# Head blocks in two halves, routing one instruction at a time, expert weights in eight parts, a shorter first clearing

## The chip, the core and the metric

The kernel runs on one core of a Trainium2 chip. TensorE (PE) does matmuls and transposes, VectorE (DVE), ScalarE (ACT) and GpSimd (POOL) the element work, and SyncE (SP) issues most transfers. Each engine runs its own instruction list in order, and semaphores are the only thing that orders one engine against another. The metric is the device time of one execution in microseconds.

## The reference

One post-norm transformer layer in float32: attention, then a mixture of eight experts of which each token uses two.

```python
x = _layernorm(x + attention(x))          # x: 16 batches, 256 tokens, 128 features; 16 heads of 8, rope, causal
logits = einsum('bsd,de->bse', x, Wg)     # 8 experts
top_vals, top_idx = top_k(softmax(logits), 2)
scores = onehot(top_idx) * top_vals / sum(top_vals)
h = relu(einsum('ebsd,edh->ebsh', x * mask, W1) + b1)      # hidden 256
y = einsum('ebsh,ehd->ebsd', h, W2) + b2
out = _layernorm(x + sum_e(y * scores_e))
```

## The kernel before

All work is placed on a hand-written time axis of beats. A batch has a frame of 288 beats, a pair of batches 576, and the expert layer has a frame of 512 beats per pair of batches, which starts before the last attention batch has ended. Tables (`BY_PAIR`, `BY_BATCH`, `BY_CHUNK`, `EXPERT_LAYER`) give the beat of each step; every engine walks through all beats and issues what is due on it. So the beats fix the order on each engine and on the SP queue, and semaphores fix the times. Where two steps are due in one beat, the order is that of the engine's `at_beat`.

Float32 matmuls are done as three fp32r products (high by high, low by high, high by low). For that each operand is split in a high part (a rounding copy on ACT) and a low part (a subtraction on DVE or POOL).

Attention for a pair `p` of batches: `load_x`, `split_x` (ACT) and `low_x` (POOL) give the split input; `project` (PE) makes q and k, `term` (DVE) and `rotate` apply the rope, `high_qk` (ACT) and `low_qk` split them again. The results lie in `parts`. `expand` then copies them by twelve transfers (`block_rows(p, k)`, k = 0 to 11, 128 KB each) into `spread`, where each head has a block of 32 partitions, as PE wants it; three transfers belong to each of four groups g of heads. `spread` has two buffers, used by even and odd pairs. In pair 0, SP issues transfers 0 to 5 and ACT 6 to 11 (`expand_first`); later SP issues all.

For each batch, `attend` runs six steps m. Each computes scores twice: once for the row maxima (`ps_max`, L532 writes the causal mask first, L554 adds the products), and, eight steps later, for the exponentials (`ps_score`, L574). Steps 0 and 1 use head groups 0 and 1, steps 2 and 3 groups 2 and 3, steps 4 and 5 all groups. `take_max` (DVE, L917) reduces the maxima, `turn_max` (PE) and `copy_max` (ACT) turn them, and `set_max` (SP, four transfers) writes them into a spare row of the head blocks, so that the second product subtracts them. `exponent` (ACT, L768), `cut` (POOL, L1153), `times_v` (PE, L608), normalisation, output projection, residual and layer norm follow.

PE starts the first step of a pair only when all twelve transfers have landed (`spread_set`). On SP the order in each pair is: `set_max` of the pair's forerunner's first batch (beat 338 of that batch), the twelve transfers (beats 386 to 510 of it), later `load_tokens` and the next `load_x`. Transfer 0 also waits until the buffer's old scores have been used (`scores_full`).

Before the first beat POOL clears both buffers of `spread` (L1181) and both of `v_aug` (L1184), and SP writes a row of ones into both buffers of `spread` by eight small transfers from a scratch row (L447). The expert weights (two transfers of 1 MB, `load_w`) are issued with `load_x(1)`; they land in `probs`, and are split in one go by `split_w`: two ACT copies (L813, L814) and two DVE subtractions (L1077, L1078), each of 128 x 2048. The first `exponent` waits for it, since it overwrites `probs`.

The two best experts are found by `routing(c)` on DVE for eight batches at a time: 18 small instructions in one beat (L979 to L1016) with one exponential on ACT between (`routing_exp`), for c = 0 in the middle of batch 11's attention, for c = 1 in the first pair of the expert layer. The expert layer (`hidden`, `relu`, `hidden_high`, `hidden_low` L1026, `add_unit`, `scale_y`, `add_y`) runs over eight pairs of batches, 16 units each.

Of the kernel before, what the change touches and what calls it, by code (L numbers as in the profile page):

```python
# [14 lines left out]
P = 128  # L15
# [37 lines left out]
    set_max=338,  # L53
# [7 lines left out]
    copy_logits=1150,  # L61
# [4 lines left out]
FIRST_BY_SP = 6  # L66
# [4 lines left out]
BY_CHUNK = dict(save_scores=380, turn_scores=340, routing_exp=14, copy_scores=360, routing=4)  # L71
# [36 lines left out]
for name, step in BY_CHUNK.items():  # L108
    AT[name] = {(hi - 1) * FRAME + BY_BATCH["copy_logits"] + step: [(c, 0)] for c, (_, hi) in enumerate(CHUNKS)}

# [48 lines left out]
def layer(nc, xT_in, x, wqkv, b4, bv, wo, bo, wg, w1, b1, w2, b2, rope, mask, ident, score_rows, out):  # L159
    with ExitStack() as ctx:  # L160
# [104 lines left out]
        w1_all = reuse(probs, 0, (UNITS, P))  # L265
        w2_all = reuse(probs, UNITS * P, (UNITS, D))
        wqkv_sb = reuse(probs, 2 * UNITS * P, (NW,))
        mask_sb = reuse(probs, 2 * UNITS * P + NW, (P,))
        bv_all = reuse(probs, 2 * UNITS * P + NW + P, (P,))
        ones = reuse(probs, 2 * UNITS * P + NW + 2 * P, (PAIR,))[0:4]  # L270
# [16 lines left out]
        zeroed = sem("zeroed")  # L287
        ones_set = sem("ones_set")
# [15 lines left out]
        spread_set = [sem("spread_set0"), sem("spread_set1")]  # L304
# [67 lines left out]
        def _(sp):  # L372
# [14 lines left out]
            def load_w():  # L387
                sp.dma_start(w1_all.rearrange("p (e t) q -> p e (t q)", t=HT), w1.rearrange("e d h -> d e h")
                             ).then_inc(w_loaded, 16)
                sp.dma_start(w2_all, w2.rearrange("e (t p) d -> p (e t) d", p=P)).then_inc(w_loaded, 16)  # L390
# [52 lines left out]
            sp.wait_ge(zeroed, 3)  # L443
            for i in range(2):
                for g in range(GROUPS):
                    dst = spread[ROWS - 1:P:ROWS, i, 1, g, :]
                    sp.dma_start(dst.bitcast(F32), ones).then_inc(ones_set, 16)  # L447

            def at_beat(beat):
                for p, _ in due("load_x", beat):  # L450
                    if p:
                        load_x(p)
                    if p == 1:
                        load_w()
                for p, k in due("expand", beat):
                    if p or k < FIRST_BY_SP:
                        expand(p, k)
# [16 lines left out]
        def _(pe):  # L474
# [37 lines left out]
            def attend(s):  # L512
# [4 lines left out]
                if maxima:  # L517
# [4 lines left out]
                    if m == 0 and n % 2 == 0:  # L522
                        pe.wait_ge(spread_set[n // 2 % 2], 12 * 16 * (n // 4 + 1))
# [12 lines left out]
                if score:  # L536
                    if ms == 0:
                        pe.wait_ge(max_set[ns % 2], GROUPS * 16 * (ns // 2 + 1))
                        if ns < 4:
                            pe.wait_ge(ones_set, 16 * 2 * GROUPS)  # L540
# [114 lines left out]
            def hidden(p, i):  # L655
                u = p * UNITS + i
                if i == 0:
                    pe.wait_ge(x1_split, p + 1)
                    if p == 0:
                        pe.wait_ge(w_split, 1)  # L660
# [64 lines left out]
        def _(act):  # L725
# [14 lines left out]
            def high_qk(p, w):  # L740
                i = p % 2
                act.wait_ge(rot_ready, 2 * p + w + 1)
                if p:
                    act.wait_ge(spread_set[1 - i], 12 * 16 * ((p - 1) // 2 + 1))
                act.activation(parts[:, 1 + w, :], rot[:, w, :], ACT.Copy).then_inc(high_ready, 1)

            def copy_v(p):
                filled(act, "values", p, 0)
                if p >= 2:
                    act.wait_ge(pv_full, 2 * p - 2)  # L750
                bank = bank_of("values", p, 0)
# [9 lines left out]
            def exponent(s):  # L761
# [4 lines left out]
                if s == 0:  # L766
                    act.wait_ge(w_split, 1)
# [22 lines left out]
            def copy_x1(n):  # L790
                copy_pass(x1T[:, n * SEQ:(n + 1) * SEQ], SEQ, ("turn_x1", n, 0))
# [8 lines left out]
            def expand_first():  # L800
                act.wait_ge(low_ready, 2)
                for k in range(FIRST_BY_SP, 12):
                    dst, src = block_rows(0, k)
                    act.dma_start(dst, src).then_inc(spread_set[0], 16)
# [6 lines left out]
            def split_w():  # L811
                act.wait_ge(w_loaded, 32)
                act.activation(w1_high[:], w1_all, ACT.Copy)  # L813
                act.activation(w2_high[:], w2_all, ACT.Copy).then_inc(w_high, 1)  # L814
# [31 lines left out]
            act.wait_ge(zeroed, 1)  # L846
# [4 lines left out]
            def at_beat(beat):  # L851
# [6 lines left out]
                for p, w in due("high_qk", beat):  # L858
# [3 lines left out]
                    if p == 1 and w == 1:  # L862
                        split_w()
# [28 lines left out]
        def _(dve):  # L892
# [71 lines left out]
            def routing(c):  # L964
# [3 lines left out]
                base = c * 11  # L968

                def done(k):  # L970
                    dve.wait_ge(route_step, base + k)

                ranks = rank[:].unsqueeze(1).to_broadcast(shape)
# [4 lines left out]
                emptied(dve, "route", hi - 1, 0)  # L978
                dve.tensor_reduce(out=r_top[:], in_=rows, axis=AXIS.X, op=ALU.max).then_inc(route_step, 1)  # L979
                done(1)  # L980
                dve.tensor_tensor(r_a[:], rows, spread_over(r_top), ALU.subtract).then_inc(route_shifted, 1)
                dve.wait_ge(route_exp, c + 1)
                dve.tensor_reduce(out=r_top[:], in_=r_exp[:], axis=AXIS.X, op=ALU.max).then_inc(route_step, 1)
                done(2)

                dve.tensor_tensor(r_a[:], r_exp[:], spread_over(r_top), ALU.is_equal).then_inc(route_step, 1)
                done(3)
# [273 lines left out]
```

## Time and profile before

| | us |
|---|---|
| median of 3 runs | 543.11 (541.93 to 543.95) |
| the profiled execution | 546.83 |
| its span, first to last instruction | 545.1 |
| busy in the span: PE / DVE / ACT / POOL | 451.0 / 375.8 / 323.6 / 264.7 |
| mean granted clock of PE, 1 is full | 0.889 |

Busy shares are means over stages with different limits: start, eight pairs of attention, expert layer. The profiled execution took 1.7 us more than its span, and 3.7 us more than the median of the runs.

### The profile page before, as it was taken

Reading aid. Unit: us, or ns where it says so; the run is one execution under the profiler, and the core shown is the slowest. Engines: PE = TensorE matmul, PEld = TensorE weight load, DVE = VectorE, ACT = ScalarE, POOL = GpSimd, SP = SyncE. Lnnn points to the kernel's source line nnn. Section 1 sums busy time; section 2 is a strip of 40 time slices with the busy share of each in tenths; the row PEclk is TensorE's granted clock in tenths of the full one; section 3 lists DMA queues with packets and bytes.
Section 4 is the critical chain, followed back from the end, with each engine's and each line's share of the span. In section 5 each row is a group of like instructions: output and inputs, shape, how many; then the busy total and the mean of one; then the engine's idle time right before and its main releaser. Section 6 shows DMA issues by size and latency. Waiting matters only on the chain.

```text
span 545.1 us, 9671 instructions
## 1 busy us (share of the span) xinstructions
PE 451.0 (83%) x3524; PEld 305.7 (56%) x3524; DVE 375.8 (69%) x709; ACT 323.6 (59%) x531; POOL 264.7 (49%) x239
## 2 busy tenths in 40 slices
PE   0472889998989985999788999698988989898982
PEld 0341555564555653656454667566766767676761
DVE  0445556876877768587575138788889897979883
ACT  2103334665664745456365557477888888888881
POOL 9011245665664745357334305245645465555553
PEclk9866577999998989799688589799999999999996
DMA  3920322214141320402300802313433424243200
GB/s 88 273 74 0 92 67 49 72 41 118 41 118 41 76 65 1 117 17 72 79 2 7 151 2 55 58 44 117 98 97 79 96 77 112 86 110 96 84 19 20
DMA packets 30271, 39.71 MB, mean 73 GB/s; under 512 B 3824, under 2 KB 14064, under 8 KB 30224
## 3 DMA queue, kind: packets, MB, share of 16 engines
q1 hardware_dynamic: 29744, 38.30, 27.8%
q10 hardware_dynamic: 480, 0.79, 0.5%
q8 instruction: 28, 0.46, 0.4%
q14 instruction: 19, 0.16, 0.1%
HBM read 23.94 MB, written 2.23 MB: 48 GB/s over the span
## 4 chain that ended last, share of the span: by engine, by line
PE 43%; DVE 15%; POOL 10%; issue 10%; ACT 9%; SPq 9%; DMA 3%; ACTq 1%; POOLq 0%; DVEq 0%
PE ps_pv L608 8%; SPq L398 7%; PE ps_max L554 6%; POOL probs L1171 4%; PE ps_max L532 4%; DVE spread L1026 4%; DMA spread<-parts 3%; PE ps_score L485 3%; PE ps_pass L482 3%; PE ps_max L485 2%; PE ps_pass L485 2%; PE ps_max L487 2%; DVE row_max L917 2%; PE ps_max L486 2%; PE ps_score L486 2%
## 5 line engine op out<-in xcount | busy, mean ns | idle before, releaser
L917 DVE TENSOR_REDUCE row_max<-ps_max 128x2 f32<-128x512 f32 (+1 forms) x192 | 126.3, 686 | 59.8 <-PE ps_max L554 59.7
L768 ACT ACTIVATE probs<-ps_score 128x1024 f32<-128x1024 f32 x96 | 98.2, 1023 | 100.6 <-PE ps_score L574 100.3
L1026 DVE TENSOR_TENSOR spread<-probs,spread 128x512 fp32r<-128x512 f32 x128 | 112.9, 893 | 29.1 <-ACT spread L836 28.6
L1153 POOL TENSOR_SCALAR_AFFINE_SELECT probs<-probs 128x512 f32<-128x512 f32 (+1 forms) x96 | 75.8, 794 | 117.3 <-ACT probs L768 117.2
L1171 POOL TENSOR_TENSOR probs<-probs 128x512 f32<-128x512 f32 x56 | 87.7, 1566 | 84.4 <-DVE probs L1038 84.4
L829 ACT ACTIVATE probs<-ps_max,b_sb 128x512 f32<-128x512 f32 x128 | 88.1, 688 | 39.7 <-PE ps_max L487 38.3
L532 PE MATMUL ps_max<-mask_bf,ident_bf 128*128 128x256 bf16 (+1 forms) x192 | 54.2, 346 | 38.9 <-DVE row_max L917 21.8
L836 ACT ACTIVATE spread<-probs 128x512 fp32r<-128x512 f32 x128 | 79.8, 624 | 0.0
L485 PE MATMUL ps_score<-spread,w_high 128*128 128x512 f32 x128 | 54.8, 428 | 19.3 <-DVE spread L1026 18.3
L608 PE MATMUL ps_pv<-probs,v_aug 128*32 128x256 f32 (+1 forms) x1024 | 60.7, 375 | 3.9 <-POOL probs L1153 3.8
L574 PE MATMUL ps_score<-spread 32*128 32x256 f32 (+1 forms) x512 | 59.9, 336 | 2.1 <-ACT probs L768 2.1
L554 PE MATMUL ps_max<-spread 31*128 31x128 f32 (+1 forms) x512 | 59.7, 335 | 2.1 <-ACT probs L768 1.4
L554 PEld LDWEIGHTS ps_max<-spread 31*128 31x128 f32 x512 | 40.3, 207 | 29.8 <-ACT probs L768 17.6
L485 PE MATMUL ps_max<-xT_high,w_high 128*128 128x512 f32 x128 | 52.3, 409 | 0.0
L532 PEld LDWEIGHTS ps_max<-mask_bf,ident_bf 128*128 128x128 bf16 x192 | 15.7, 102 | 64.1 <-DVE row_max L917 31.0
L486 PE MATMUL ps_score<-spread,w_low 128*128 128x512 f32 x128 | 51.0, 399 | 0.0
L487 PE MATMUL ps_max<-xT_low,w_high 128*128 128x512 f32 x128 | 51.0, 398 | 0.0
L486 PE MATMUL ps_max<-xT_high,w_low 128*128 128x512 f32 x128 | 51.0, 398 | 0.0
L487 PE MATMUL ps_score<-spread,w_high 128*128 128x512 f32 x128 | 50.9, 398 | 0.0
L1038 DVE SCALAR_TENSOR_TENSOR probs<-ps_score,b_sb,early 128x512 f32<-128x512 f32 x64 | 47.4, 741 | 0.8 <-PE ps_score L487 0.8
L608 PEld LDWEIGHTS ps_pv<-probs,v_aug 128*32 128x32 f32 x1024 | 31.4, 123 | 28.4 <-issue 11.2
L485 PEld LDWEIGHTS ps_score<-spread,w_high 128*128 128x128 f32 x128 | 24.3, 190 | 38.1 <-DVE spread L1026 34.0
(111 smaller groups left out, 688.8 us busy)
## 6 DMA issues: line engine op xcount, KB each, us to landing
early<-score_rows SPq DMA_DIRECT2D x32, 512.0 KB, 4.9
spread<-parts SPq DMA_DIRECT2D x90, 128.0 KB, 2.7
early<-in_xT SPq DMA_DIRECT2D x8, 256.0 KB, 3.1
x_bo<-in_x SPq DMA_DIRECT2D x8, 256.0 KB, 3.0
out<-probs SPq DMA_DIRECT2D x8, 256.0 KB, 5.2
probs<-in_w SPq DMA_DIRECT2D x1, 1024.0 KB, 5.8
spread<-neg_max SPq DMA_DIRECT2D x64, 4.0 KB
spread<-parts ACTq DMA_DIRECT2D x6, 128.0 KB, 3.7
```

What stands on the lines that cost most here:

```text
L485: pe.matmul(dst, w_high, rows_high, start=start, stop=False)
L486: pe.matmul(dst, w_low, rows_high, start=False, stop=False)
L487: return pe.matmul(dst, w_high, rows_low, start=False, stop=stop)
L532: pe.matmul(dst, ident_bf[:], mask_bf[:].unsqueeze(1).to_broadcast([P, count, P]), start=True, stop=False, skip_group_check=True)
L554: mm = pe.matmul(ps_max[:, bank, i * width:(i + 1) * width], spread[rows, n // 2 % 2, 0, g, qs], spread[rows, n // 2 % 2, 1, g, keys], sta ...
L608: last = pe.matmul(dst, v, rows, start=(i == 0 and part == 0), stop=(i == 1 and part == 1), skip_group_check=True)
L768: act.activation(probs[:, n % 2, m * 2 * BANK:(m + 1) * 2 * BANK], ps_score[:].rearrange("p a b -> p (a b)"), ACT.Exp, scale=SCALE).then_i ...
L829: act.activation(hid[:, u % HIDS, :], ps_hid[u % 3], ACT.Relu, bias=b1_sb[:, i:i + 1]).then_inc(hid_ready, 1)
L836: act.activation(hid_high[:, u % HIDS, :], hid[:, u % HIDS, :], ACT.Copy).then_inc(hid_high_ready, 1)
L917: dve.tensor_reduce(out=dst, in_=ps_max[:, bank, :].rearrange("p (g q) -> p g q", q=q), axis=AXIS.X, op=ALU.max).then_inc(max_read[bank], 1)
L1026: dve.tensor_tensor(hid_low[:, u % HIDS, :], hid[:, u % HIDS, :], hid_high[:, u % HIDS, :].bitcast(F32), ALU.subtract).then_inc(hid_split, 1)
L1171: pool.tensor_tensor(z2T[:, p % 2, :], before, y_scaled[:, n % 2, :], ALU.add).then_inc(y_added, 1)
```

## The change

- **Clearing.** POOL now clears at the start only a small constant. DVE clears the first buffer of `spread` (zeros for the query half, ones for the key half) as its first work. POOL clears `v_aug` and the second buffer right after `low_x(0)`. Since the key half is set to one in whole and the transfers overwrite all but the spare rows, the eight transfers of ones and PE's wait for them go.
- **Head blocks in two halves.** Transfers 0 to 5 (groups 0 and 1) and 6 to 11 count on semaphores of their own. PE waits for the first half at step 0 and for the second at step 2. The first half may be issued two score steps earlier than the second as far as `scores_full` goes. In pair 0, ACT issues the odd transfers and SP the even ones. The beats of `expand` and `set_max` stay.
- **Expert weights in eight parts.** They land in the second half of `x1T` (a place for one of the two at a time). W1 is loaded at beat 370 of batch 0, W2 at beat 370 of batch 5 after SP has waited for the split of W1. ACT rounds one part (128 x 512) at beat 230 of each of batches 2 to 9, DVE subtracts at beat 250. The first `exponent` waits no longer for the split; `copy_x1(8)` waits for all of it.
- **Routing.** The 18 DVE instructions are issued 16 beats apart, at beats 4, 20, ... 276 after `copy_logits` of the last batch of the chunk. `routing_exp` stays at beat 14, `turn_scores` at 340.

```diff
-    set_max=338,
+    set_max=338, load_w=370,
...
+    high_w=230,
...
+    copy_logits=1150, low_w=250,
...
-FIRST_BY_SP = 6
+FIRST_BY_ACT = (1, 3, 5, 7, 9, 11)
+W_PARTS = 4
+W_SPLIT = 2
+W_LOAD = (0, 5)
...
-BY_CHUNK = dict(save_scores=380, turn_scores=340, routing_exp=14, copy_scores=360, routing=4)
+BY_CHUNK = dict(save_scores=380, turn_scores=340, routing_exp=14, copy_scores=360,
+                routing=tuple(4 + 16 * k for k in range(18)))
...
-        w1_all = reuse(probs, 0, (UNITS, P))
-        w2_all = reuse(probs, UNITS * P, (UNITS, D))
...
+        w_raw = reuse(x1T, BATCHES * SEQ // 2, (UNITS, P))
...
             def expand(p, k):
                 if k == 0:
                     sp.wait_ge(low_ready, 2 * p + 2)
-                    if p >= 2:
-                        sp.wait_ge(scores_full, STEPS * (2 * p - 2))
+                    if p < 2:
+                        sp.wait_ge(spread_cleared[p], 2)
+                if p >= 2 and k % 6 == 0:
+                    sp.wait_ge(scores_full, STEPS * (2 * p - 2) - (2 if k == 0 else 0))
                 dst, src = block_rows(p, k)
-                sp.dma_start(dst, src).then_inc(spread_set[p % 2], 16)
+                sp.dma_start(dst, src).then_inc(spread_set[p % 2][k // 6], 16)
...
-            sp.wait_ge(zeroed, 3)
-            for i in range(2):
-                for g in range(GROUPS):
-                    dst = spread[ROWS - 1:P:ROWS, i, 1, g, :]
-                    sp.dma_start(dst.bitcast(F32), ones).then_inc(ones_set, 16)
...
+            def load_w(k):
+                if k == 0:
+                    src, dst = w1.rearrange("e d h -> d e h"), w_raw.rearrange("p (e t) q -> p e (t q)", t=HT)
+                else:
+                    sp.wait_ge(w_split, W_PARTS)
+                    src, dst = w2.rearrange("e (t p) d -> p (e t) d", p=P), w_raw
+                sp.dma_start(dst, src).then_inc(w_loaded, 16)
...
-                    if m == 0 and n % 2 == 0:
-                        pe.wait_ge(spread_set[n // 2 % 2], 12 * 16 * (n // 4 + 1))
+                    if m in (0, 2) and n % 2 == 0:
+                        pe.wait_ge(spread_set[n // 2 % 2][m // 2], 6 * 16 * (n // 4 + 1))
...
             def copy_x1(n):
+                if n == BATCHES // 2:
+                    act.wait_ge(w_split, 2 * W_PARTS)
...
+            def high_w(k):
+                part = slice(k % W_PARTS * UNITS // W_PARTS, (k % W_PARTS + 1) * UNITS // W_PARTS)
+                act.wait_ge(w_loaded, 16 * (k // W_PARTS + 1))
+                act.activation((w1_high, w2_high)[k // W_PARTS][:, part, :], w_raw[:, part, :], ACT.Copy).then_inc(w_high, 1)
...
-            act.wait_ge(zeroed, 1)
+            act.wait_ge(neg_half_set, 1)
...
+            dve.memset(spread[:, 0, 0].bitcast(F32), 0.0).then_inc(spread_cleared[0], 1)
+            dve.memset(spread[:, 0, 1].bitcast(F32), 1.0).then_inc(spread_cleared[0], 1)
             dve.wait_ge(wqkv_high_ready, 1)
...
+            def low_w(k):
+                part = slice(k % W_PARTS * UNITS // W_PARTS, (k % W_PARTS + 1) * UNITS // W_PARTS)
+                dve.wait_ge(w_high, k + 1)
+                dve.tensor_tensor((w1_low, w2_low)[k // W_PARTS][:, part, :], w_raw[:, part, :],
+                                  (w1_high, w2_high)[k // W_PARTS][:, part, :].bitcast(F32), ALU.subtract).then_inc(w_split, 1)
...
-            pool.memset(spread[:].bitcast(F32), 0.0).then_inc(zeroed, 1)
...
                 for p, _ in due("low_x", beat):
                     low_x(p)
+                    if p == 0:
+                        clear(0)
+                        clear(1)
```

`clear(i)` holds POOL's memsets of `v_aug` buffer i and, for i = 1, of the second `spread` buffer. `routing(c, k)` holds instruction k of the 18, with the waits that it had.

## Rows read from the trace of the kernel before

**Rows 1.** Windows: us, busy PE, PEld, DVE, ACT, POOL (count), clock, DMA share, GB/s
```profile
30.18:70.60 40.42, 26.31 (x139) 15.27 (x139) 22.61 (x30) 10.33 (x11) 10.09 (x10) 0.58 0.18 44
...
102.53:131.07 28.54, 26.94 (x342) 16.90 (x339) 22.70 (x49) 18.49 (x29) 18.20 (x20) 1.00 0.27 69
...
132.72:163.82 31.10, 28.23 (x341) 17.76 (x341) 22.72 (x48) 18.32 (x28) 18.21 (x20) 0.95 0.27 70
...
194.92:233.15 38.23, 30.95 (x341) 19.84 (x341) 27.40 (x64) 17.31 (x27) 17.06 (x19) 0.82 0.21 50
...
369.00:394.40 25.40, 23.60 (x101) 18.00 (x100) 21.89 (x36) 20.65 (x38) 14.19 (x10) 1.00 0.43 111
```

**Rows 2.** Waits: who waited for whom, us in total, times, longest
```profile
PE ps_max L532 <- DMA spread<-parts: 16.1, 6, 7.9
```

**Rows 3.** Timeline of the start: start, us, what, idle before
```profile
1.29 6.92 POOL L1181 MEMSET spread<- 128x8192 f32 x1
...
5.09 0.61 ACT L738 ACTIVATE xT_high<-early 128x512 fp32r<-128x512 f32 x1
...
12.20 1.26 POOL L1124 TENSOR_TENSOR xT_low<-early,xT_high 128x512 fp32r<-128x512 f32 x1
...
13.51 0.79 PE L485 MATMUL ps_pass<-xT_high,wqkv_high 128*128 128x512 f32 x1 [13.51 <-POOL xT_low L1124]
```

**Rows 4.** Timeline of the first head blocks, and a window ahead of them
```profile
21.55 4.60 SPq L398 DMA_DIRECT2D spread<-parts  x6
...
30.18 0.61 PE L532 MATMUL ps_max<-mask_bf,ident_bf 128*128 128x256 bf16 x2 [7.91 <-DMA spread<-parts]
...
13.51:21.55 8.04, 6.43 (x24) 4.69 (x24) 5.52 (x9) 1.89 (x3) 1.28 (x1) 1.00 1.00 296
```

**Rows 5.** Timeline at the split of the expert weights
```profile
47.14 2.29 DVE L1077 TENSOR_TENSOR w_low<-probs,w_high 128x2048 fp32r<-128x2048 f32 x1 [5.69 <-ACT w_high L814]
...
52.30 1.21 PE L532 MATMUL ps_max<-mask_bf,ident_bf 128*128 128x512 bf16 x2 [10.46 <-DVE row_max L917]
```

**Rows 6.** Timeline of SP's queue and of PE at pair 3
```profile
119.69 2.15 SPq L405 DMA_DIRECT2D spread<-neg_max  x4
121.94 8.56 SPq L398 DMA_DIRECT2D spread<-parts  x12
...
132.72 0.39 PE L532 MATMUL ps_max<-mask_bf,ident_bf 128*128 128x256 bf16 x2 [1.66 <-DMA spread<-parts]
...
140.83 0.39 PE L532 MATMUL ps_max<-mask_bf,ident_bf 128*128 128x256 bf16 x2
```

**Rows 7.** Issues of the page: count, KB each, median us from issue to landing
```profile
spread<-parts SPq DMA_DIRECT2D x90, 128.0 KB, 2.7
...
probs<-in_w SPq DMA_DIRECT2D x1, 1024.0 KB, 5.8
```

**Rows 8.** Windows in which PE's granted clock is low (columns as in the first group)
```profile
133.50:137.00 3.50, 3.50 (x20) 2.13 (x17) 2.51 (x4) 1.67 (x3) 0.64 (x1) 0.51 0.03 7
...
218.80:225.50 6.70, 6.64 (x49) 5.25 (x53) 2.99 (x10) 1.03 (x1) 0.95 (x2) 0.50 0.37 83
...
346.40:352.50 6.10, 6.03 (x15) 4.78 (x16) 4.82 (x6) 1.65 (x3) 2.93 (x2) 0.54 0.21 39
```

**Rows 9.** Timeline of DVE's routing and of PE after it, both chunks
```profile
211.53 0.27 DVE L979 TENSOR_REDUCE r_top<-logits 128x16 f32<-128x128 f32 x1
211.83 1.16 DVE L981 TENSOR_TENSOR r_a<-logits,r_top 128x128 f32<-128x128 f32 x1
...
217.91 0.29 DVE L1016 TENSOR_TENSOR score<-r_hot,r_top 128x128 f32<-128x128 f32 x1
...
218.86 0.39 PE L532 MATMUL ps_max<-mask_bf,ident_bf 128*128 128x256 bf16 x1 [6.62 <-DVE row_max L917]
...
346.47 0.80 PE L485 MATMUL ps_score<-spread,w_high 128*128 128x512 f32 x1 [4.46 <-DVE spread L1026]
```

**Rows 10.** Costliest groups: count, busy, mean ns of one, idle before
```profile
L1026 DVE TENSOR_TENSOR spread<-probs,spread 128x512 fp32r<-128x512 f32 x128 | 112.9, 893 | 29.1 <-ACT spread L836 28.6
```

More of the change, by code:

```diff
@@ L108 @@
 for name, step in BY_CHUNK.items():
-    AT[name] = {(hi - 1) * FRAME + BY_BATCH["copy_logits"] + step: [(c, 0)] for c, (_, hi) in enumerate(CHUNKS)}
+    AT[name] = beats(step, (CHUNKS[1][1] - CHUNKS[0][1]) * FRAME, len(CHUNKS),
+                     (CHUNKS[0][1] - 1) * FRAME + BY_BATCH["copy_logits"])
 FIRST = min(min(at) for at in AT.values())
@@ L303, in layer @@
         low_ready = sem("low_ready")
-        spread_set = [sem("spread_set0"), sem("spread_set1")]
+        spread_set = [[sem(f"spread_set{i}{half}") for half in range(2)] for i in range(2)]
         max_full = [sem("max_full0"), sem("max_full1"), sem("max_full2")]
@@ L452, in at_beat @@
                         load_x(p)
-                    if p == 1:
-                        load_w()
+                for n, _ in due("load_w", beat):
+                    if n in W_LOAD:
+                        load_w(W_LOAD.index(n))
                 for p, k in due("expand", beat):
-                    if p or k < FIRST_BY_SP:
+                    if p or k not in FIRST_BY_ACT:
                         expand(p, k)
@@ L743, in high_qk @@
                 if p:
-                    act.wait_ge(spread_set[1 - i], 12 * 16 * ((p - 1) // 2 + 1))
+                    for half in range(2):
+                        act.wait_ge(spread_set[1 - i][half], 6 * 16 * ((p - 1) // 2 + 1))
                 act.activation(parts[:, 1 + w, :], rot[:, w, :], ACT.Copy).then_inc(high_ready, 1)
@@ L801, in expand_first @@
                 act.wait_ge(low_ready, 2)
[L802 removed]
+                act.wait_ge(spread_cleared[0], 2)
+                for k in FIRST_BY_ACT:
                     dst, src = block_rows(0, k)
[L804 removed]
+                    act.dma_start(dst, src).then_inc(spread_set[0][k // 6], 16)
             def setup_mask():
@@ L861, in at_beat @@
                         expand_first()
-                    if p == 1 and w == 1:
-                        split_w()
+                for n, _ in due("high_w", beat):
+                    if 0 <= n - W_SPLIT < 2 * W_PARTS:
+                        high_w(n - W_SPLIT)
                 for p, _ in due("copy_v", beat):
@@ L980, in routing @@
[L980 to L987, printed above, removed]
-                dve.tensor_tensor(r_a[:], r_a[:], ranks, ALU.mult).then_inc(route_step, 1)
@@ L1093, in at_beat @@
                         add_bv()
-                    if p == 1 and k == 3:
-                        split_w()
+                for n, _ in due("low_w", beat):
+                    if 0 <= n - W_SPLIT < 2 * W_PARTS:
+                        low_w(n - W_SPLIT)
                 for n, _ in due("normalise", beat):
@@ L1103, in at_beat @@
                     copy_logits(n)
-                for c, _ in due("routing", beat):
-                    routing(c)
+                for c, k in due("routing", beat):
+                    routing(c, k)
                 for p, _ in due("low_x1", beat):
```

141 lines of the change are left out of this document (78 added, 63 removed).

## The prediction

> **What bounds the kernel now.** I first cut the span into windows, one per pair of batches [rows 1]. The reader is to see three kinds of stage. The first pair takes 40.4 us with PE busy for 26.3 and its clock at 0.58 on the mean. The stretch 102.5 to 131.1 is a pair that nothing disturbs: 28.5 us, clock 1.00, PE busy 26.9, DVE 22.7. The pairs beside it need 31.1 at 0.95, and that of the first routing 38.2 at 0.82. So in attention PE is the bound, as long as nothing stops it; what is to be won is what stops it. The second view, the waits, names the stops: PE's wait for the head blocks, 16.1 us in six, the longest 7.9, so (16.1 - 7.9) / 5 = 1.64 for each of the others [rows 2]. The third, the timeline, gives the single holes: 13.5 us before the first matmul [rows 3], 10.5 at the weights' split [rows 5], 6.6 and 4.5 at the two routings [rows 9]. The fourth, windows after such holes, shows that each hole is paid twice: PE's clock is at its lower level (1.2 GHz) for 3.5 us after a wait of 1.66, and for 6 to 7 us after the routings [rows 8]. Work at half clock takes twice as long, so 3.5 us of it cost 1.75 at most; I take 1.6, since the windows are not at 0.50 throughout.
>
> **The change, part by part.**
>
> *Clearing.* PE's first matmul waited for low_x on POOL, which stood behind 6.92 us of clearing and more. Its input, the rounded x, was ready at 5.09 + 0.61 = 5.70 [rows 3]. With POOL free it starts there and lasts 1.26, so PE starts at about 7.0 instead of 13.51: **-6.5**. DVE's own clearing, 2 x 2048 columns, is no operation of this trace. Its nearest row is POOL's 8192 columns in 6.92 [rows 3]: half of that is 3.5 us, from below it is nothing, from above I allow twice POOL's price, 6.9. It begins near 0.8 and stands ahead of the split of the projection weights, which waits for an ACT copy that ends at about 5.1, where the next one begins; the cover is therefore 4.3 us, and at the upper bound PE starts about 2 us later. I take 3.5, hidden. The Trainium skill (VectorE: DVE Perf Modes, Zero memsets can be issued as uint32) gives one cycle per element; by an estimate from its 0.96 GHz that is 4.3 us, and the term would be the same. No memset on DVE is in this trace. POOL's moved clearing costs (4096 + 4224) / 8192 x 6.92 = 7.0 us behind low_x(0), until about 14; low_x(1) is queued behind it and is wanted only after the first head blocks, copy_v(0) after the first part of it. Nothing waits. SP loses eight issues there, and load_x(1) moves up with it.
>
> *First head blocks.* From issue to PE's start it took 30.18 - 21.55 = 8.6 us [rows 4]. Ahead of them two weight transfers of 1 MB kept the queues at full share and 296 GB/s [rows 4]. Both are gone, and PE needs half of the twelve, three issues on each queue at 4.60 / 6 = 0.77, then a landing of 2.7 [rows 4, 7]: 5.0. Bounds: 4.4 with faster issue, 8.6 if nothing is gained. I take 5.2: **-3.4**.
>
> *Weights' split.* DVE waited 5.69 for ACT's two copies and subtracted for twice 2.29; PE lost 10.46 [rows 5]. All of it leaves the first pair: **-10.4**. It comes back as eight parts, one in each of batches 2 to 9. DVE's price for a part lies between 2.29 / 4 = 0.57 [rows 5] and the 0.89 of an equal subtraction in the expert layer [rows 10], ACT's is like it in size. DVE idles 28.5 - 22.7 = 5.8 us in a pair [rows 1], PE's waits are not tied to DVE's sum, and the beats 230 and 250 lie where maxima and exponentials are closest. Between nothing and 8 x 0.89 = 7 I take **+2**.
>
> *Where the loads go.* W1 is now on SP between set_max(0) and the twelve transfers of pair 1: one more issue and 1 MB in front, 3.5 us at 296 GB/s [rows 4]. Half of it lies beside the issue of the six. Pair 1's wait of 1.64 can thus shrink to nothing or grow by 3; I take **-0.6**. W2 holds SP until W1 is split; behind it stand load_tokens and a load_x, both needed much later. ACT waits for it in batch 6, about 8 us after its issue by the beats; it lands 5.8 after its issue [rows 7], so I charge nothing, 2 us at worst.
>
> *Halves.* SP is what is late: set_max starts at 119.69, the twelve issues run from 121.94 to 130.50, and PE goes on at 132.72 after 1.66 [rows 6]. The sixth issue ends at about 121.94 + 6 x 0.71 = 126.2 and lands 2.7 later, at 128.9, 2.1 us before PE comes (131.06). The second half lands as before, at 132.7, and its first reader is step 2, at 140.83 [rows 6]: still early by about 5 when PE runs at full clock. The softer wait on scores_full gains nothing: SP is behind set_max then. Four waits besides those of pairs 0 and 1: 4 x 1.64 = **-6.6**; and the low clock behind each: 4 x 1.6 = **-6.4**, bounded by 0 (other waits pull the clock down as well) and by 8. The next thing to be late is DVE's maxima, which the undisturbed pair of 28.5 contains.
>
> A rule of the Trainium skill speaks against this part: DMA: Bandwidth & Descriptors, Issuing engines are not separate DMA queues, says that transfers of all issuing engines share the same 16 DMA engines and interleave. If the twelve so mix, the first half would land with the second, and the terms of this part would be nothing. The issues 0.71 apart against a landing of 2.7 [rows 6, 7] speak for landing in order.
>
> *Routing, batches 0 to 7.* The burst runs from 211.53 to 218.20, PE waits 6.62 [rows 9] and then has 6.7 us at half clock [rows 8], worth 3.2: 9.8 leave. What comes back: 18 instructions, 6.7 us on DVE, in a batch where DVE idles 5.8 / 2 = 2.9 [rows 1], so 3.8 at least if DVE becomes the bound there. One routing instruction took 1.16 instead of 0.29 [rows 9] with POOL at work; the subtractions of the expert layer show the same as a mean of 0.89 [rows 10]. About twelve of the 18 read two operands from SBUF and will now run beside POOL's cuts; I add 0.1 for each: 4.9 in all. **-4.9**, between -9.8 and 0.
>
> The Trainium skill (SBUF — State Buffer, SBUF: two separate sides) names a mechanism: DVE and POOL share a port pair as an exclusive lock, which a DVE instruction with two SBUF inputs contends for against a POOL one that reads SBUF. The 1.16 agrees. It speaks against the spreading, since in the burst POOL mostly stood still.
>
> *Routing, batches 8 to 15.* PE's wait is 4.46, and 6.1 us at half clock [rows 8, 9] are worth 2.9: 7.4 leave. A pair of the expert layer has DVE busy 21.9 of 25.4 [rows 1]; the 272 beats of the spread routing are 13.5 us, with 1.9 idle. 5.3 of instructions come back less that: **-4.0**, between -7.4 and +1.
>
> *Clock of the first two pairs.* With the hole of 10.5 gone, part of the half-clock stretch in the first pair goes too [rows 1]: **-2**, between 0 and -6.
>
> **Sum.** 6.5 + 3.4 + 10.4 + 0.6 + 6.6 + 6.4 + 4.9 + 4.0 + 2 - 2 = 42.8. The profiled execution took 546.8 and the median is 543.1, so 504 by the one and 500 by the other. I forecast **502**.
>
> **Rivals.**
>
> (a) *DVE, with POOL in its way, takes the routing's gain.* For it: the 1.16 and the 0.89 [rows 9, 10]. Against: 2.9 us of idle DVE in the batch. The two routing terms vanish: 502 + 9 = 511.
>
> (b) *The freed pairs meet the next bound*, exponentials and maxima lengthened by the weight parts. For it: DVE 22.7 of 28.5, ACT 18.5 [rows 1]. Against: the undisturbed pair itself. Half clock and waits stay half, the parts cost 7: 502 + 6.5 + 5 = 514.
>
> (c) *The first half lands no earlier* (above): 502 + 13 + 1.7 = 517.
>
> (d) *Slower: TensorE stays at its low clock through attention*, as in the first pair [rows 1], because routing and parts turn a few long holes into many short ones. A 31.1 us pair would grow by up to 24, since its 28 us of work double but for what is hidden. It decides when two pairs more than before run so: 2 x 24 = 48 beats the 43 gained. For it: 0.58 in the first pair with PE busy 65%. Against: the later pairs at 0.95 to 1.00, which have short waits already. All six: some 645.
>
> **From these to the numbers.** Forecast 0.60, own range 492 to 510; (a) 0.15, (b) 0.12, (c) 0.06, (d) 0.03; more than forecast (first pairs at full clock, no charge for parts or routing: 502 - 6 - 2 - 9 = 485) 0.04. Half a per cent, 2.7 us, is what a measurement can tell from no change. All but (d) are faster by more; I leave 0.01 for no change, slower 0.03, faster 0.96. The range 488 to 519 takes in (a) to (c) and the bounds of single terms, and leaves (d) and the extreme of the last case out.
>
> **What would show it.** In the new profile: first matmul near 7, first L532 near 20; no wait of PE for L1077's successor; first L532 of pairs 2 to 5 and 7 without a wait on the head blocks and with clock 1.00 behind them; pairs at 28.5 to 29.5; no hole in the pair of the first routing, but a length of 32 to 34; expert pairs still 25.4. Wrong would be: pairs that stay at 31, low clock behind step 2 (second half late), ACT waiting for W2 in batch 6, PE waiting longer at pair 1 than 1.6.

## The result, and the profile after

The changed kernel takes 517.66 us (median of four runs, 516.46 to 518.47) against 542.63 for the kernel before in the same comparison: a ratio of 0.9535 [0.9508, 0.9563]. 25.0 us were gained of some 43: the time lies inside the wide range of 488 to 519, but outside the forecast's own of 492 to 510.

The profiled execution took 517.81 us, its span 516.1. The start, from the timeline (start, us, what, idle before):

```profile
1.30 1.76 DVE L1111 MEMSET spread<- 128x2048 f32 x1 [1.30 <-PEq L1289]
...
5.16 0.82 DVE L1114 TENSOR_TENSOR wqkv_low<-probs,wqkv_high 128x640 fp32r<-128x640 f32 x1
5.73 1.38 POOL L1158 TENSOR_TENSOR xT_low<-early,xT_high 128x512 fp32r<-128x512 f32 x1 [4.66 <-ACT xT_high L745]
...
7.16 0.79 PE L494 MATMUL ps_pass<-xT_high,wqkv_high 128*128 128x512 f32 x1 [7.16 <-POOL xT_low L1158]
...
14.15 2.35 DVE L1096 TENSOR_TENSOR parts<-early,parts 128x512 fp32r<-128x512 f32 x2
...
14.59 1.36 POOL L1158 TENSOR_TENSOR xT_low<-early,xT_high 128x512 fp32r<-128x512 f32 x1
...
16.53 6.82 SPq L412 DMA_DIRECT2D spread<-parts  x6
16.54 6.21 ACTq L817 DMA_DIRECT2D spread<-parts  x6
...
23.38 0.61 PE L541 MATMUL ps_max<-mask_bf,ident_bf 128*128 128x256 bf16 x2 [5.83 <-DMA spread<-parts]
```

PE's first matmul is at 7.16 where it was at 13.51 [rows 3], and DVE's clearing delays nobody: DVE goes on at 5.16, and PE's last wait is for POOL. But the first attend (PE's first L541, the mask of the first scores) is at 23.38 and not near 20. The head blocks are issued at 16.53, 9.37 us after the first matmul (8.04 before, [rows 3, 4]); 0.9 of the 1.3 more is that POOL's second low_x runs beside DVE's two subtractions, which take 2.35 where they took 1.47 before. And from issue to PE it takes 6.85.

The pairs 0 to 6, as windows from each pair's first L541 to the next (columns as in the windows of before; 51.63 is the second L541 of pair 1, the first is at 50.79):

```profile
23.38:51.63 28.25, 25.00 (x139) 14.66 (x139) 17.56 (x28) 6.99 (x11) 9.84 (x9) 0.62 0.43 127
51.63:84.67 33.04, 31.00 (x330) 19.04 (x330) 21.89 (x41) 17.81 (x27) 17.94 (x19) 0.81 0.27 69
84.67:116.74 32.07, 29.96 (x343) 19.18 (x340) 23.81 (x51) 19.24 (x31) 18.67 (x20) 0.89 0.27 68
116.74:145.93 29.19, 27.06 (x343) 17.03 (x340) 23.73 (x51) 19.25 (x31) 18.67 (x20) 1.00 0.40 104
145.93:178.04 32.11, 30.00 (x343) 19.25 (x340) 23.81 (x51) 19.23 (x31) 18.65 (x20) 0.89 0.28 74
178.04:212.11 34.07, 30.28 (x343) 19.06 (x340) 28.75 (x66) 18.82 (x30) 18.78 (x21) 0.90 0.22 57
212.11:245.06 32.95, 31.60 (x342) 19.98 (x342) 23.06 (x50) 17.35 (x28) 16.44 (x19) 0.84 0.25 60
```

Pair 0 lost 12.2 us (40.42 before) and pair 5, that of the first routing, 4.2 (38.23) [rows 1]. Together with pair 1, which now carries two of the weights' parts, pair 0 lost 11.1 (61.3 for 72.3). What didn't come is the rest: pairs 2 and 4 are no faster than the 31.1 of before [rows 1], though PE no longer waits for head blocks in them. Only pair 3 is near 28.5 to 29.5, and its clock is the only one at 1.00. So the holes are gone and the low clock is not. What stands in their place, from PE's timeline in pair 2 (the first four rows: its waits of 0.2 us and more for maxima and for exponentials) and from windows:

```profile
100.25 0.28 PE L541 MATMUL ps_max<-mask_bf,ident_bf 128*128 128x256 bf16 x1 [0.31 <-DVE row_max L931]
101.82 0.39 PE L541 MATMUL ps_max<-mask_bf,ident_bf 128*128 128x256 bf16 x1 [0.31 <-DVE row_max L931]
113.02 0.33 PE L561 MATMUL ps_max<-spread 31*128 31x128 f32 x2 [0.36 <-ACT probs L778]
115.42 0.33 PE L561 MATMUL ps_max<-spread 31*128 31x128 f32 x2 [0.28 <-ACT probs L778]
...
101.50:108.50 7.00, 6.69 (x54) 5.22 (x56) 3.28 (x10) 1.87 (x3) 2.21 (x4) 0.52 0.19 43
133.50:140.50 7.00, 6.60 (x97) 4.53 (x101) 4.80 (x13) 3.43 (x6) 3.04 (x5) 1.00 0.27 65
```

Waits of 0.3 us for the maxima come where the odd batch begins, and from the second of them on PE runs for 7 us at 0.52. In pair 3 the same two waits occur at 132.24 and 133.81, and the clock stays at 1.00: the waits alone don't decide. One such wait also stands in the undisturbed pair of the kernel before, whose clock is 1.00 [rows 1]:

```profile
119.13 0.28 PE L532 MATMUL ps_max<-mask_bf,ident_bf 128*128 128x256 bf16 x1 [0.31 <-DVE row_max L917]
```

### The profile page after: what moved, and what is told of

Its sections match the earlier page's. It is cut to its first block, busy times and chain, and to the rows that moved or that the text cites. A ratio compares the mean times of both kernels' runs of the same rounds, so it can differ in the third digit from the quotient of the medians.

```text
span 516.1 us, 9691 instructions
## 1 busy us (share of the span) xinstructions
PE 447.1 (87%) x3524; PEld 304.4 (59%) x3524; DVE 381.7 (74%) x717; ACT 323.3 (63%) x537; POOL 261.9 (51%) x240
## 4 chain that ended last, share of the span: by engine, by line
PE 45%; DVE 21%; ACT 12%; issue 10%; POOL 8%; DMA 2%; SPq 0%; POOLq 0%; ACTq 0%; DVEq 0%
PE ps_pv L615 8%; PE ps_max L561 7%; DVE row_max L931 6%; POOL probs L1205 5%; DVE spread L1056 5%; PE ps_max L541 4%; ACT probs L778 3%; PE ps_pass L494 3%; PE ps_score L494 3%; PE ps_max L494 2%; ACT spread L849 2%; PE ps_max L496 2%; PE ps_max L495 2%; PE ps_score L495 2%; PE ps_score L496 2%
## 5 line engine op out<-in xcount | busy, mean ns | idle before, releaser
L1056 DVE TENSOR_TENSOR spread<-probs,spread 128x512 fp32r<-128x512 f32 x128 | 111.3, 879 | 25.6 <-ACT spread L849 25.2
L1187 POOL TENSOR_SCALAR_AFFINE_SELECT probs<-probs 128x512 f32<-128x512 f32 (+1 forms) x96 | 77.2, 808 | 93.2 <-ACT probs L778 92.9
L541 PE MATMUL ps_max<-mask_bf,ident_bf 128*128 128x256 bf16 (+1 forms) x192 | 53.1, 333 | 16.7 <-DVE row_max L931 9.9
L615 PE MATMUL ps_pv<-probs,v_aug 128*32 128x256 f32 (+1 forms) x1024 | 59.5, 370 | 4.3 <-POOL probs L1187 4.3
L561 PE MATMUL ps_max<-spread 31*128 31x128 f32 (+1 forms) x512 | 57.9, 326 | 3.7 <-ACT probs L778 2.9
L581 PE MATMUL ps_score<-spread 32*128 32x256 f32 (+1 forms) x512 | 57.3, 324 | 3.4 <-ACT probs L778 3.4
L561 PEld LDWEIGHTS ps_max<-spread 31*128 31x128 f32 x512 | 38.9, 200 | 29.8 <-ACT probs L778 20.0
L615 PEld LDWEIGHTS ps_pv<-probs,v_aug 128*32 128x32 f32 x1024 | 31.1, 122 | 28.2 <-issue 9.8
L581 PEld LDWEIGHTS ps_score<-spread 32*128 32x128 f32 x512 | 38.5, 198 | 5.6 <-ACT probs L778 5.3
```

What stands on the lines that cost most here:

```text
L561: mm = pe.matmul(ps_max[:, bank, i * width:(i + 1) * width], spread[rows, n // 2 % 2, 0, g, qs], spread[rows, n // 2 % 2, 1, g, keys], sta ...
L581: last = pe.matmul(ps_score[:, half, i * width:(i + 1) * width], spread[rows, n // 2 % 2, 1, g, keys], spread[rows, n // 2 % 2, 0, g, qs], ...
L615: last = pe.matmul(dst, v, rows, start=(i == 0 and part == 0), stop=(i == 1 and part == 1), skip_group_check=True)
L1056: dve.tensor_tensor(hid_low[:, u % HIDS, :], hid[:, u % HIDS, :], hid_high[:, u % HIDS, :].bitcast(F32), ALU.subtract).then_inc(hid_split, 1)
```

## The experiments

Each ratio is to the kernel before, timed alongside. Differences between two experiments are told by their medians; windows and timelines come from one profiled execution of each.

**The halves, alone and taken away.** First the kernel before with the halves and nothing else:

```diff
-                if p >= 2:
-                    sp.wait_ge(scores_full, STEPS * (2 * p - 2))
+            if p >= 2 and k % 6 == 0:
+                sp.wait_ge(scores_full, STEPS * (2 * p - 2) - (2 if k == 0 else 0))
...
-                    if m == 0 and n % 2 == 0:
-                        pe.wait_ge(spread_set[n // 2 % 2], 12 * 16 * (n // 4 + 1))
+                    if m in (0, 2) and n % 2 == 0:
+                        pe.wait_ge(spread_set[n // 2 % 2][m // 2], 6 * 16 * (n // 4 + 1))
```

> The kernel before, with nothing of the change but the halves: PE waits for six head blocks at step 0 and for the other six at step 2, SP's wait for the scores is split likewise. The forecast's theory gives 13.0 us less (four waits of 1.64 and 1.6 of low clock behind each), about 530, with pairs 3, 4 and 7 at 28.5 to 29.5 in place of 31.1. If the clock falls anyway behind the next waits, it is 536 to 543.

It took 529.93 us, ratio 0.9793 [0.9723, 0.9864], some 11 us less (7 to 15 by the interval). The windows of pairs 2, 3 and 4, and of pair 6:

```profile
100.15:128.57 28.42, 26.83 (x342) 16.96 (x340) 22.53 (x49) 18.33 (x29) 18.24 (x20) 1.00 0.26 66
128.57:156.98 28.41, 26.81 (x342) 16.96 (x340) 22.54 (x49) 18.33 (x29) 18.22 (x20) 1.00 0.31 80
156.98:185.36 28.38, 26.79 (x342) 16.97 (x340) 22.54 (x49) 18.34 (x29) 18.23 (x20) 1.00 0.30 76
...
222.79:251.46 28.67, 27.50 (x344) 17.02 (x342) 22.88 (x51) 18.46 (x30) 17.02 (x19) 1.00 0.23 61
```

Wait and low clock are gone together, as the term had it. For the first pair the halves alone do little: its first attend is at 29.67, 30.18 before [rows 4].

Then the changed kernel without them:

```diff
-                if p >= 2 and k % 6 == 0:
-                    sp.wait_ge(scores_full, STEPS * (2 * p - 2) - (2 if k == 0 else 0))
+                if p >= 2 and k == 0:
+                    sp.wait_ge(scores_full, STEPS * (2 * p - 2))
...
-                    if m in (0, 2) and n % 2 == 0:
-                        pe.wait_ge(spread_set[n // 2 % 2][m // 2], 6 * 16 * (n // 4 + 1))
+                    if m == 0 and n % 2 == 0:
+                        for half in range(2):
+                            pe.wait_ge(spread_set[n // 2 % 2][half], 6 * 16 * (n // 4 + 1))
```

> The changed kernel, with the transfers of the head blocks in one piece again: PE waits for all twelve at step 0, and SP for all of the pair's scores before the first of them. The forecast's theory (the halves are worth four waits of 1.6 us and the low clock behind each, 13.0 us) gives 517.7 + 13 = 530 or more, with PE's waits for the head blocks back at pairs 2 to 5. The rival (the clock falls about as often without these waits, behind waits for the maxima) gives only the waits themselves at most: 518 to 524.

The median is 527.21, but the four runs lie between 519.56 and 528.99, and the interval of the ratio (of the two shorter runs), 0.9639 [0.9539, 0.974], is 519 to 530 us: it takes in the rival's numbers and ends at the theory's. In the changed kernel this is inconclusive.

**The weights' parts in other beats.** The same instructions, two in each of batches 3, 5, 7 and 9 at beats 62 and 64, in place of one in each of batches 2 to 9 at beats 230 and 250:

```diff
-    high_w=230,
+    high_w=(62, 64),
...
-    copy_logits=1150, low_w=250,
+    copy_logits=1150, low_w=(62, 64),
...
-                    if 0 <= n - W_SPLIT < 2 * W_PARTS:
-                        high_w(n - W_SPLIT)
+                    if n % 2 and 0 <= n - 3 + j < 2 * W_PARTS:
+                        high_w(n - 3 + j)
...
```

> The changed kernel, with the weights' parts moved from late beats of batches 2 to 9 (one part a batch) to the early beats of batches 3, 5, 7 and 9 (two parts each), where the previous pair's maxima do not press. If the parts make the maxima late that PE waits for, and so pull the clock down, pairs 1 to 4 go from a mean of 31.6 us toward the undisturbed 28.5 to 29.5: 8 to 12 us less, 506 to 510. If the waits for the maxima of 0.3 us and the falls of the clock come without the parts as well, the time stays within 2 us of 517.7.

505.47 us (502.44 to 508.06), ratio 0.9321 [0.926, 0.9383]: 12.2 less than the changed kernel by the medians, 11.6 by the ratios. The windows of pairs 2 to 6 (from each pair's second L541, 0.4 to 0.5 us behind the first), and two of PE's waits for maxima in pair 2:

```profile
82.30:110.92 28.62, 26.74 (x341) 16.97 (x341) 23.73 (x52) 19.61 (x32) 18.20 (x20) 1.00 0.27 70
110.92:139.54 28.62, 26.75 (x340) 16.97 (x341) 23.74 (x52) 19.60 (x32) 18.20 (x20) 1.00 0.44 116
139.54:168.16 28.62, 26.75 (x340) 16.97 (x340) 23.73 (x52) 19.60 (x32) 18.23 (x20) 1.00 0.31 79
168.16:202.97 34.81, 31.11 (x341) 19.60 (x341) 28.93 (x66) 18.50 (x30) 19.29 (x21) 0.85 0.22 57
202.97:231.35 28.38, 27.01 (x341) 17.02 (x342) 22.74 (x51) 17.70 (x28) 15.95 (x19) 1.00 0.24 61
...
98.47 0.28 PE L541 MATMUL ps_max<-mask_bf,ident_bf 128*128 128x256 bf16 x1 [0.31 <-DVE row_max L931]
...
105.21 0.28 PE L541 MATMUL ps_max<-mask_bf,ident_bf 128*128 128x256 bf16 x1 [0.71 <-DVE row_max L931]
```

DVE's busy time in pair 2 is 23.73 against 23.81 in the changed kernel, ACT's 19.61 against 19.24: the same work. Pairs 2 and 4 are 3.5 us shorter each, by their clock. That is not the whole difference. Of the 12.4 us between the two profiled executions, 1.6 lie in pairs 0 and 1, 7.5 in pairs 2 to 4, 4.5 in pair 6 and 1.2 in the start; pair 5 and all behind pair 6 take 2.4 more. Pair 6 carries no part and is 32.95 at 0.84 against 28.4 at 1.00: what moves the clock there isn't shown. The start isn't the parts' either: DVE's two subtractions took 1.47 this time.

The waits themselves hardly became shorter. In pairs 2 to 4 PE has 15 waits of 0.2 us or more in the changed kernel, 5.0 us together, and 9 here, 4.3 together; the clock falls twice there and never here, though the early parts bring a wait of 0.71 in each pair. Three other executions with early parts (among the experiments below) have 9 as well and one fall, in pair 2, which is then 31.4 to 31.6 long; so only pairs 3 and 4 are free of it in all of them. DVE's timeline of the changed kernel shows what a part did:

```profile
97.48 0.78 DVE L1108 TENSOR_TENSOR w_low<-x1T,w_high 128x512 fp32r<-128x512 f32 x1
98.19 0.34 DVE L940 RECIPROCAL recip<-ps_pass 128x32 f32<-128x32 f32 x1
98.57 0.42 DVE L942 TENSOR_TENSOR attn<-ps_pass,recip 128x256 f32<-128x256 f32 x1
98.91 1.28 DVE L931 TENSOR_REDUCE row_max<-ps_max 128x4 f32<-128x512 f32 x2
```

It stands without a gap in front of the reciprocals, the products and the maxima of the batch's end. These maxima begin 2.69 us behind the ones ahead of the part, and 2.20 in the kernel with early parts: 0.5 later. PE's two waits behind them are 0.31 and 0.31 (100.25 and 101.82) in place of 0.15 and 0.31, and between them the clock falls.

**Which engine's parts.** With ACT's copies early and DVE's subtractions late in the same batches:

```diff
-    copy_logits=1150, low_w=(62, 64),
+    copy_logits=1150, low_w=(250, 252),
```

> The kernel with the parts in the early beats of batches 3, 5, 7 and 9, but only ACT's copies there; DVE's subtractions are back in late beats of the same batches, two in each. If DVE's subtractions among the maxima pull the pairs down, pairs 1 to 4 run at 31 to 32 us again and the time is 512 to 518. If ACT's copies among the exponentials did, it stays at 505 to 507.

And with DVE's early and ACT's late, in the even batch ahead:

```diff
-    high_w=(62, 64),
+    high_w=(230, 232),
...
-                    if n % 2 and 0 <= n - 3 + j < 2 * W_PARTS:
-                        high_w(n - 3 + j)
+                    if n % 2 == 0 and 0 <= n - 2 + j < 2 * W_PARTS:
+                        high_w(n - 2 + j)
```

> The kernel with the parts in the early beats, but ACT's copies late in the even batches 2, 4, 6 and 8, two in each; DVE's subtractions stay in the early beats of 3, 5, 7 and 9. With DVE's subtractions late the time was 510.2 of 505.5. If ACT's copies among the exponentials cost as well, pairs 2 to 4 are above 28.6 us and the time is 508 to 513; if only DVE's cost, it stays at 505 to 507.

510.22 us, ratio 0.9437 [0.9383, 0.9491], and 509.60, ratio 0.9396 [0.9335, 0.9457]. So it seems to be neither engine alone: each costs 4 to 5 us by the medians. For ACT's copies this is less sure: the second interval overlaps that of the early parts, and in both profiled executions 1.1 and 1.4 us are the start's. Pairs 3 and 4 of the first (the window of pair 3 begins at its second L541; from the first it is 30.75 too):

```profile
111.44:141.68 30.24, 28.07 (x340) 17.75 (x340) 23.58 (x50) 19.37 (x30) 17.72 (x21) 0.94 0.41 106
141.68:172.43 30.75, 28.33 (x340) 17.79 (x341) 24.11 (x51) 19.37 (x30) 18.27 (x21) 0.94 0.27 71
```

and of the second:

```profile
113.14:142.08 28.94, 26.77 (x342) 16.95 (x340) 24.18 (x51) 19.35 (x31) 18.26 (x20) 1.00 0.44 115
142.08:174.05 31.97, 29.89 (x343) 19.12 (x340) 24.37 (x51) 19.25 (x31) 18.26 (x20) 0.89 0.30 76
```

In the second, pairs 3 and 4 carry the same work and differ by a fall of the clock in one of them. Pair 3, with waits of up to 0.6 us and no fall, is 0.3 us longer than with early parts; pair 4, with a fall, is 3 us longer than pair 3.

**Halves undone where the parts don't disturb.** The same edit as above, on the kernel with early parts:

> The kernel with the parts in the early beats (505.5 us), with the halves undone. The forecast's terms for them, 6.6 and 6.4, and the first head blocks' share (PE's first attend came 3.9 us later in the changed kernel without halves) give 518 to 522. If the clock's falls only move, 507 to 511.

522.71 us, ratio 0.963 [0.9584, 0.9675]: 17.2 more than with halves. PE's first attend is at 25.71 instead of 22.14, 3.6 of it; 13.6 remain for the later pairs, forecast at 13.0. PE stands again before the first L541 of pairs 1, 3, 4, 5 and 7, for 2.35, 1.60, 1.55, 1.18 and 2.27 us, until the twelfth transfer has landed. The clock doesn't fall behind each of these waits: in pair 3 it is 1.00, in pair 4 0.94.

**Routing.** On the kernel with early parts, in one beat again:

```diff
-                routing=tuple(4 + 16 * k for k in range(18)))
+                routing=(4,) * 18)
```

> The kernel with the parts in the early beats (505.5 us), with the routing in one beat again in place of 18. The forecast's terms for the spreading, 4.9 and 4.0, give 514.4: PE's waits of 6.6 and 4.5 us come back with the low clock behind them. If the spread instructions cost on DVE and on the clock what the burst cost PE, the time stays within 2 us of 505.5.

514.96 us, ratio 0.9529 [0.9471, 0.9586]: 9.5 more by the medians (8.9 by the forecast), 8.4 between the profiled executions: 2.9 in the pair of the first routing, 4.3 behind pair 6, where the second routing lies, and most of the rest in the start, which isn't the routing's. PE waits as before [rows 9], and the pair is 37.64 for 34.81:

```profile
192.27 0.40 PE L541 MATMUL ps_max<-mask_bf,ident_bf 128*128 128x256 bf16 x1 [6.86 <-DVE row_max L931]
...
169.11:206.75 37.64, 29.90 (x343) 19.27 (x340) 28.39 (x67) 18.06 (x29) 18.18 (x20) 0.82 0.23 57
```

What the spread routing still costs is in the timelines of DVE, ACT and PE of the kernel with early parts:

```profile
183.61 1.16 DVE L995 TENSOR_TENSOR r_a<-logits,r_top 128x128 f32<-128x128 f32 x1
...
184.81 0.31 ACT L807 ACTIVATE r_exp<-r_a 128x128 f32<-128x128 f32 x1 [1.71 <-DVE r_a L995]
...
185.44 0.40 PE L541 MATMUL ps_max<-mask_bf,ident_bf 128*128 128x256 bf16 x1 [1.41 <-DVE row_max L931]
...
184.50:195.00 10.50, 9.31 (x75) 6.45 (x79) 6.84 (x21) 2.81 (x5) 2.11 (x4) 0.51 0.40 99
```

ACT's exponential is at beat 14 still, its input on DVE is now at beat 20; ACT stands 1.71 us with an exponential of the scores behind it, PE 1.41, and 10.5 us at 0.51 follow. I tried two other places:

```diff
-BY_CHUNK = dict(save_scores=380, turn_scores=340, routing_exp=14, copy_scores=360,
-                routing=tuple(4 + 16 * k for k in range(18)))
+BY_CHUNK = dict(save_scores=380, turn_scores=340, routing_exp=82, copy_scores=360,
+                routing=tuple(64 + 12 * k for k in range(18)))
```

> The kernel with the parts in the early beats, with the routing's 18 instructions on beats 64, 76 to 268 in place of 4, 20 to 276, and the routing's exponential on ACT behind its input (beat 82 in place of 14). In the kernel with early parts ACT waited 1.71 us at that exponential with two exponentials of the scores behind it, PE waited 1.41 for maxima among the first routing instructions, and 10 us at the low clock followed. If the first instructions' place is what the spread routing still costs, the pair of the first routing goes from 34.8 to 29 to 31 us and the time to 499 to 502. If the sum of DVE's work is, it stays at 505.

```diff
-BY_CHUNK = dict(save_scores=380, turn_scores=340, routing_exp=14, copy_scores=360,
-                routing=tuple(4 + 16 * k for k in range(18)))
+BY_CHUNK = dict(save_scores=652, turn_scores=612, routing_exp=42, copy_scores=632,
+                routing=tuple(4 + 32 * k for k in range(18)))
```

> The kernel with the parts in the early beats (505.5 us), with the routing's 18 instructions 32 beats apart in place of 16, so that each chunk's routing lies over two batches; the exponential on ACT follows its input (beat 42), and what turns and stores the scores comes 272 beats later. If the spread routing still costs what DVE's idle time of 2.4 us a batch does not hold, twice the idle time takes it: the pair of the first routing and the one behind it (34.8 and 28.4) lose 3 to 5 us together, 500 to 503. If the clock falls behind any wait of the kind, the time stays at 504 to 508.

The first took 507.78 us, ratio 0.9345 [0.9295, 0.9396], no gain: ACT's wait is gone, and with it PE's 1.41 in the middle of the pair, but PE waits 0.92 and 1.18 for maxima at its end and at the beginning of the next. From first L541 to first L541 the pair is 33.72 (34.73 with early parts) and the next 31.27 (28.46). This speaks for the sum of DVE's work and not for the place of the first instructions. The second agrees and still doesn't gain, 507.62 us, ratio 0.9359 [0.9274, 0.9444]:

```profile
166.00:195.39 29.39, 27.16 (x342) 17.05 (x342) 25.74 (x59) 18.32 (x30) 18.43 (x21) 1.00 0.25 62
...
213.53 2.14 SPq L419 DMA_DIRECT2D spread<-neg_max  x4
215.77 6.62 SPq L429 DMA_DIRECT2D score_rows<-scoreT  x16
...
228.68 0.61 PE L541 MATMUL ps_max<-mask_bf,ident_bf 128*128 128x256 bf16 x2 [4.29 <-DMA spread<-parts]
...
226.00:240.00 14.00, 10.48 (x90) 5.32 (x94) 5.33 (x13) 4.09 (x6) 2.62 (x4) 0.51 0.41 106
```

The routing's pair came down from 34.81 to 29.39. But I had moved the store of the scores, 16 issues, to where SP issues it between the maxima and the head blocks of the next pair: the head blocks were issued only behind them, from 222.49, PE waited 4.29 for them, and 14 us at 0.51 followed. Over two batches with the store elsewhere wasn't tried.

**The start.** On the changed kernel, whole groups by queue, and POOL's second clearing later:

```diff
-FIRST_BY_ACT = (1, 3, 5, 7, 9, 11)
+FIRST_BY_ACT = (3, 4, 5, 9, 10, 11)
```

> The changed kernel, with each queue issuing three neighbouring head blocks of a half (ACT 3, 4, 5 and 9, 10, 11) in place of every second one. If the two queues' issues slow each other because neighbours of one group are on both at once (1.14 us an issue against 0.77), the first six land 2 to 3 us earlier, PE's first attend is at 20.5 to 21.5 instead of 23.4, and the time is 515 to 516. If the queues slow each other whatever they carry, the first attend stays near 23.4 and the time at 517.7.

```diff
-                    if p == 0:
-                        clear(0)
-                        clear(1)
+                    if p < 2:
+                        clear(p)
```

> The changed kernel, with POOL's clearing of the second buffer put behind the second low_x, so that low_x(1) no longer runs at the moment when DVE makes the first heads' low parts. If POOL's low_x held up DVE there (2.35 us for two instructions), what matters is whether POOL works beside it at all: with the low_x ahead of it the first expand comes 0.9 us earlier and the time is near 516.8. The rival: the first attend hangs on the landing, and later waits for the maxima take the 0.9 us up: no difference, 517 to 518.

The first took 517.27 us, ratio 0.9547 [0.9487, 0.9607]. Its first attend is at 21.77, but most of that comes from DVE's two subtractions, which ran before POOL's low_x this time (13.80, 1.47 us in place of 2.35). From issue to attend it is 6.47 against 6.85: a gain of 0.4 us, not of 2 to 3, and hardly that: 6.67 in the run with three edits below, against 6.66 to 6.90 in those with the old order. The second took 515.02, ratio 0.9505 [0.9453, 0.9557]: the 2.35 are 1.47 (as they were in the run before, without this edit) and the first attend is at 22.23, 1.15 earlier. Both ratios' intervals overlap that of the changed kernel, so neither gain is shown in the time.

> The changed kernel with three edits together: the weights' parts in the early beats of batches 3, 5, 7 and 9, whole groups by queue, and the second clearing behind the second low_x. If what they gave one by one adds up (12.2, 0.4 and 2.6 us below 517.7), the time is 502.5. If the start's gains are lost in the low clock of the first pairs, it stays at 505.5.

These three edits together took 507.99 us, ratio 0.9374 [0.9303, 0.9446]: nothing beyond the early parts alone. Three of its four runs are at 507.4 to 508.7 and one at 502.58; in the profiled one pair 2 is 31.56, with a fall of the clock, where the kernel with early parts has 28.62.

## Why the prediction was right in sign and 16 us off

**The step that failed** is the weights' split, the +2 for the parts that come back. Its durations were right (0.78 on DVE, 0.64 on ACT), and it said itself that beats 230 and 250 lie where maxima and exponentials are closest; but I charged busy time against idle time of a pair. Moving the parts gave 12.2 us back. In the profiled executions 7.5 of it lie in pairs 2 to 4, nearly all by PE's clock, which falls among waits of 0.3 us; 4.5, also by the clock, lie in pair 6, which carries no part, and 1.2 in the start. So the price of the parts' place is shown in the time; how it reaches pair 6 is not. 502 + 12.2 is 514.2. The mechanism is rival (b)'s, freed pairs that meet maxima and exponentials lengthened by the parts, and so, nearly, is its time of 514; but (b) had half of the waits for head blocks stay, and those all went. Rival (c) gave 517, the nearest number, by chance: the runs exclude its mechanism, since the first half does land in time. Rival (d)'s reason, a few long holes turned into many short ones with a low clock behind them, came true in small: two of pairs 2 to 4, and not all of attention.

**Halves, -13.0**: right in sum. Alone 11, on top of early parts 13.6; but the low clock was charged behind each of the four waits, and it doesn't follow each. The rule cited against them, that transfers of all issuing engines share the same DMA engines and interleave (the Trainium skill, DMA: Bandwidth & Descriptors, Issuing engines are not separate DMA queues), did not decide here: pairs 2 to 4 have no wait of PE for head blocks at all, and the sixth transfer landed 2.5 to 6.3 us before PE came to them.

**Routing, -8.9**: near in sum, 9.5 by the medians, with 2.9 for the forecast's 4.9 in the first routing and 4.3 for its 4.0 in the second. Some of the 18 instructions did meet POOL, with 1.16 and 1.29 us in place of 0.29, as the rule cited against the spreading has it (the Trainium skill, SBUF — State Buffer, SBUF: two separate sides), and the spreading pays all the same; the price is in the 34 us of the first routing's pair, forecast at 32 to 34. ACT's exponential, left on a beat ahead of its input, was not foreseen.

**Clearing, -6.5**: 6.35, and the two memsets on DVE take 1.76 each, the 3.5 that I took, not the 4.3 that I estimated from the Trainium skill (VectorE: DVE Perf Modes, Zero memsets can be issued as uint32).

**First head blocks, -3.4**: mis-sized. From issue to attend it takes 6.85, not 5.2 (1.7), and the issue comes 1.3 later behind PE's start; together 3.0 of the 3.4 are missing. The weights ahead were not what made it slow: the issues on the two queues lasted 6.2 and 6.8 us without them, 4.6 [rows 4] and 5.1 with them, and where PE needs all twelve, it takes 10.4 from issue to attend without them (early parts, halves undone) and 8.6 with them [rows 4]. Why, stays open; the order of the blocks on the queues made 0.4 at most.

**Weights out of the first pair, -10.4, and clock, -2**: right for pair 0, 12.2; over pairs 0 and 1 it is 11.1. **Loads, -0.6**: pair 1 waits no longer for head blocks, as forecast. **W2** kept nobody waiting on ACT. **Expert pairs**: 25.4 as before.

514.2 and 3.0 make 517.2, but 1.2 us of the start are in both: without it, 516.0 of the 517.7. **Open** is what lets the clock fall at one pair's waits and not at the same waits of another. The runs only show that more waits go with more falls (in pairs 2 to 4: 15 and two with the late parts, 12 and one with ACT's alone late, 9 and none or one with early parts), and what one fall costs.

## What to carry to other kernels

Work put into an engine's idle time is free only at the place where nothing that a busier engine waits for is queued behind it: look at what ends the idle time in that beat, not at the sum of the stage. Where an instruction is spread over beats, move what reads it, and whatever its new end pushes in front of another queue's urgent transfers. A wait of a few tenths of a us is to be priced with the low clock that can follow it, here 3 us for 0.3; but it is a risk and not a sum, since a wait of 0.71 was followed by none. And one profiled execution can be the lucky one: look whether the windows that changed are those in which the edit works.

## What the runs showed of the hardware

- A fall of TensorE's clock to its lower level costs about 3 us of a 28.6 us pair, and can follow waits of 0.3 us; it need not follow waits of 0.71 or 1.60. Runs of one kernel differ by it: with early parts 502.44, 505.43, 505.52 and 508.06 us at granted clocks of 0.937, 0.931, 0.931 and 0.924.
- Whether DVE's two subtractions at 14 us took 1.47 or 2.35 us seems to hang on whether POOL's subtraction (low_x) had started beside the second: with DVE's start 0.3 us earlier (13.82, POOL at 14.71) it was 1.47, and the next DVE copy took 1.28 in place of 0.21. In one run with the same start of DVE and POOL at 14.59 it was 2.58.
- DVE's clearing of 2048 columns took 1.76 us, POOL's 8192 6.92 [rows 3]: 0.86 and 0.84 ns a column.
